# Turning the normalised x of an attention tile with a transposing DMA instead of TensorE

### Which function is being tuned?

```python
def attn(x_q, c, W_Q, b_Q, W_K, b_K, W_V, b_V, W_O, b_O):     # 16 heads of 32
    Q = (x_q @ W_Q + b_Q).reshape(B, L, H, dk).transpose(0, 2, 1, 3)
    K = (c @ W_K + b_K).reshape(B, S, H, dk).transpose(0, 2, 1, 3)
    V = (c @ W_V + b_V).reshape(B, S, H, dk).transpose(0, 2, 1, 3)
    scores = jnp.einsum('bhld,bhsd->bhls', Q, K) / jnp.sqrt(jnp.float32(dk))
    ctx = jnp.einsum('bhls,bhsd->bhld', jax.nn.softmax(scores, axis=-1), V)
    return ctx.transpose(0, 2, 1, 3).reshape(B, L, H * dk) @ W_O + b_O

def ffn(x, Wq, routers, leaf_values, Wout_w, Wout_b):
    gate = jax.nn.sigmoid((x @ Wq.T) @ routers.T)             # 255 gates
    return (leaf_probs(gate) @ leaf_values) @ Wout_w.T + Wout_b   # 256 leaves

x = x + attn(layernorm(x), ctx, ...)
x = x + ffn(layernorm(x), ...)
```

### Which lines change?

The eight TensorE transposes of a tile and ScalarE's copy of them out of PSUM are gone. SyncE issues one transposing DMA a tile instead, from `xnh` to `xT`; that of tile t+2 stands behind the store of query tile t and ahead of its three reloads. `xnh` has two buffers now, for which the query bias moves to a tensor of its own. The loads of x from the third block of four tiles on, and of two weights of the second layer, are issued from ScalarE's queue in the bodies of tiles 0 to 3, and no longer from SyncE's. The query tiles' stores and reloads are otherwise the same.

```diff
-        bq_s = xnh[:, 1, 0, :]
-        ones16 = xnh[:, 1, 1, 0:P]
+        bias_room = sb("bias_room", [P, D + P], F16)
+        bq_s = bias_room[:, 0:D]
+        ones16 = bias_room[:, D:D + P]
...
+        def turned(i, par):
+
+            return 8 * (i - par) + 16
...
+            def turn_x(i, par):
+
+                wait(sp, xnl_done, i + 1)
+                sp.sem_inc(x_go, 1)
+                sp.dma_start_transpose(xT[:, par].rearrange("p (c t) -> p c t", t=P),
+                                       xnh[:, par].rearrange("p a n -> p (a n)")).then_inc(xT_in[par], 16)
+
+            def stack_queries(t, par, turn=True):
 
                 wait(sp, ql_done, t + 1)
                 sp.dma_start(q_rows[par], qh[:]).then_inc(q_out, 16)
+                if turn:
+                    turn_x(t + 2, par)
                 wait(sp, q_out, 16 * t + 16)
                 for at, a in enumerate((0, 1, 0)):
                     sp.dma_start(qs[rows_of(at), par].rearrange("p r g t -> p r (g t)"),
...
+            turn_x(0, 0)
             sp.dma_start(k_rows, khl[:].rearrange("p a c s -> p a (c s)")).then_inc(k_out, 16)
             sp.wait_ge(k_out, 16)
...
-            for t in range(2):
-                stack_queries(t, t)
+            turn_x(1, 1)
+            stack_queries(0, 0)
...
-            for t in range(2, 5):
-                for q in range(2 * t - 2, 2 * t):
-                    sp.dma_start(xs[:, q * XQ * D:(q + 1) * XQ * D], x_v[q]).then_inc(x_in[q], 16)
-                stack_queries(t, t % 2)
-            sp.dma_start(wout_f[:], chunked(WoutT)).then_inc(wout_in, 16)
-            sp.dma_start(lf_f[:], chunked(leafvT)).then_inc(lf_in, 16)
-            stack_queries(5, 1)
-            with sp.Fori(3, NT // 2) as j:
+            stack_queries(1, 1)
+            with sp.Fori(1, NT // 2 - 1) as j:
                 for par in range(2):
                     stack_queries(2 * j + par, par)
+            for t in range(NT - 2, NT):
+                stack_queries(t, t % 2, turn=False)
...
-            def x_T(i, par):
-                wait(pe, xnh_done, i + 1)
-                wait(pe, xnl_done, i + 1)
...
-                for a in range(2):
-                    for k in range(KC):
-                        at = (a * KC + k) * P
-                        mm = nc.tensor.transpose(xT_bank[:, at:at + P], xnh[:, 0, a, k * P:(k + 1) * P], ident16[:])
-                mm.then_inc(xT_mm, 1)
...
             def q_chunks(i, par, ms):
                 if ms[0] == 0:
-                    wait(pe, xT_ready, i + 1)
+                    wait(pe, xT_in[par], turned(i, par))
...
-            def x_high(i):
+            def x_high(i, par):
                 wait(act, xn_done, i + 1)
-                wait(act, xT_mm, i)
-                nc.scalar.activation(xnh[:, 0, 0, :], xn[:, 0, :], ACT.Copy).then_inc(xnh_done, 1)
-
-            def x_T_out(i, par):
-                wait(act, xT_mm, i + 1)
-                wait(act, q_mm, i - 1)
-                nc.scalar.activation(xT[:, par, :].bitcast(F32), xT_bank.bitcast(F32), ACT.Copy).then_inc(xT_ready, 1)
+                wait(act, xT_in[par], turned(i - 2, par))
+                nc.scalar.activation(xnh[:, par, 0, :], xn[:, 0, :], ACT.Copy).then_inc(xnh_done, 1)
+
+            def more_x(q):
+
+                act.dma_start(xs[:, q * XQ * D:(q + 1) * XQ * D], x_v[q]).then_inc(x_in[q], 16)
...
+                    if isinstance(i, int) and i in (0, 1, 2) and g in (1, 3):
+                        more_x(2 * i + 2 + g // 2)
+                    if isinstance(i, int) and (i, g) == (3, 1):
+                        act.dma_start(wout_f[:], chunked(WoutT)).then_inc(wout_in, 16)
+                    if isinstance(i, int) and (i, g) == (3, 3):
+                        act.dma_start(lf_f[:], chunked(leafvT)).then_inc(lf_in, 16)
```

More of the change, by code:

```diff
@@ L170, in build @@
         k_out, q_out, ks_in = sem("k_out"), sem("q_out"), sem("ks_in")
+        x_go = sem("x_go")
+        xT_in = [sem("xT_in0"), sem("xT_in1")]
         qs_in = [sem("qs_in0"), sem("qs_in1")]
@@ L175, in build @@
             "stats_done", "aggr_done", "veps_done", "rstd_done", "xn_done", "xnh_done", "xnl_done", "xb_done"))
-        xT_mm, xT_ready, q_mm, qh_done, ql_done = (sem(n) for n in (
-            "xT_mm", "xT_ready", "q_mm", "qh_done", "ql_done"))
+        q_mm, qh_done, ql_done = (sem(n) for n in ("q_mm", "qh_done", "ql_done"))
         s_mm, max_done, sub_done, exp_done, pT_mm, pTh_done, pTl_done, pv_mm = (sem(n) for n in (
@@ L227, in max_room @@
                     bank[:, 0, GS:GS + 160], bank[:, 7, 0:256])[n]
-        xT_bank = bank[:, 0, :].bitcast(F16)
         q_bank = bank[:, 6, :]
@@ L309, in by_head @@
                 return rows[:, a].rearrange("(r p) n -> p r n", p=DK)
-            def stack_queries(t, par):
+            def turn_x(i, par):
[4 more added lines that the diff above has]
+            def stack_queries(t, par, turn=True):
                 wait(sp, ql_done, t + 1)
                 sp.dma_start(q_rows[par], qh[:]).then_inc(q_out, 16)
+                if turn:
+                    turn_x(t + 2, par)
                 wait(sp, q_out, 16 * t + 16)
@@ L427, in scores @@
                 wait(pe, sub_done, n - 1)
[L428 to L431, removed]
                 if isinstance(i, int) and (i, g) == (TPB, 0):
@@ L570, in body @@
                         project(i - 2, [2, 3])
-                    if g == 1 and has(i, 3):
-                        x_T(i + 3, 1 - par)
                     if g == 1 and has(i, 2):
@@ L1129, in body @@
                         probs_high(i, g - 1)
-                    if g == 1 and has(i, 3):
-                        x_T_out(i + 3, 1 - par)
                     if has(i, 0):
@@ L1145, in body @@
                     if g == 3 and has(i, 4):
-                        x_high(i + 4)
+                        x_high(i + 4, par)
                     if isinstance(i, int) and (i, g) in ((0, 3), (1, 0), (1, 1), (1, 2)):
@@ L1235, in rstd_of, with x_low @@
                 nc.gpsimd.tensor_tensor(rstd[:, 0:1], veps[:, 0:1], mhalf[:, 0:1], ALU.pow).then_inc(rstd_done, 1)
-            def x_low(i):
+            def x_low(i, par):
                 wait(pool, xnh_done, i + 1)
-                nc.gpsimd.tensor_tensor(xnh[:, 0, 1, :], xn[:, 0, :], xnh[:, 0, 0, :], ALU.subtract).then_inc(xnl_done, 1)
+                nc.gpsimd.tensor_tensor(xnh[:, par, 1, :], xn[:, 0, :], xnh[:, par, 0, :], ALU.subtract).then_inc(xnl_done, 1)
             def x_bias(i):
@@ L1263, in body @@
                 if has(i, 4):
-                    x_low(i + 4)
+                    x_low(i + 4, par)
                 if isinstance(i, int) and i == -4:
```

### Where does the old version spend its time?

The page is one execution under the profiler, slowest core; times in us unless marked ns, Lnnn a source line. Parts: engine busy times, 40 slices in busy tenths (PEclk is TensorE's granted clock), DMA queues, the critical chain, the costliest instruction groups (busy, mean ns, idle before and its releaser), DMA issues.

```text
span 525.5 us, 15651 instructions
## 1 busy us (share of the span) xinstructions
PE 462.9 (88%) x5490; PEld 364.4 (69%) x5490; DVE 418.9 (80%) x978; ACT 308.8 (59%) x589; POOL 173.2 (33%) x278
## 2 busy tenths in 40 slices
PE   4589499899999999998999999987975888898894
PEld 4268478777888888886887887875544666666661
DVE  0857288788999989898889989878637899998974
ACT  1424386567677676686667667655626567556740
POOL 2342174334435435334444444512110111111100
PEclk9889789999999999999999999999989899999999
DMA  8941476521221221211221221221000012111123
GB/s 266 383 138 60 102 287 237 184 71 50 70 80 50 82 68 50 94 59 52 71 80 50 70 80 50 70 78 56 2 1 0 2 80 81 81 62 59 80 81 120
DMA packets 35264, 47.78 MB, mean 91 GB/s; under 512 B 8397, under 2 KB 24781, under 8 KB 34332
## 3 DMA queue, kind: packets, MB, share of 16 engines
q1 hardware_dynamic: 34936, 47.30, 26.4%
q10 hardware_dynamic: 292, 0.01, 0.0%
HBM read 29.89 MB, written 17.09 MB: 89 GB/s over the span
## 4 chain that ended last, share of the span: by engine, by line
PE 51%; DVE 18%; DMA 13%; issue 7%; ACT 6%; SPq 3%; POOL 1%; DVEq 0%; ACTq 0%
PE bank L492 11%; PE bank L516 10%; PE bank L450 7%; DMA wk_f<-q_rows 5%; DMA q_rows<-qh 5%; PE bank L663 5%; PE bank L633 4%; PE bank L464 4%; DVE wv_f L1008 3%; PE bank L437 2%; SPq L317 2%; DVE st L967 2%; DVE wk_f L982 2%; PE bank L480 2%; PE bank L505 2%
## 5 line engine op out<-in xcount | busy, mean ns | idle before, releaser
L492 PE MATMUL bank<-xT,wq_s 128*128 128x128 f16 x1536 | 102.8, 223 | 0.0
L492 PEld LDWEIGHTS bank<-xT,wq_s 128*128 128x128 f16 x1536 | 94.3, 100 | 0.0
L516 PE MATMUL bank<-wo_s,v_room 128*128 128x512 f16 x384 | 93.2, 379 | 0.7 <-ACT v_room L1101 0.7
L826 DVE TENSOR_REDUCE mx<-bank 128x4 f32<-128x308 f32 x128 | 60.6, 474 | 32.1 <-PE bank L437 29.6
L840 DVE TENSOR_TENSOR pT<-bank,pT 103x384 f16<-103x384 f32 x128 | 69.8, 545 | 16.1 <-ACT pT L1090 15.0
L1084 ACT ACTIVATE pr<-df,dq 128x308 f32<-128x308 f32 x128 | 70.5, 550 | 20.1 <-DVE df L834 19.3
L1090 ACT ACTIVATE pT<-bank 103x384 f16<-103x384 f32 x128 | 62.4, 488 | 33.3 <-PE bank L450 32.2
L450 PE MATMUL bank<-ident,pr 128*103 128x128 f32 x384 | 71.1, 294 | 10.8 <-ACT pr L1084 8.3
L1239 POOL TENSOR_TENSOR xnh<-xn,xnh 128x512 f16<-128x512 f32 x32 | 37.6, 1174 | 108.6 <-ACT xnh L1073 108.6
L1248 POOL TENSOR_TENSOR cxh<-cx,cxh 128x256 f16<-128x256 f32 x64 | 42.9, 670 | 76.4 <-ACT cxh L1096 76.4
L834 DVE TENSOR_TENSOR df<-bank,mx 128x308 f32<-128x308 f32 x128 | 60.3, 471 | 4.4
(11 more groups left out here) (111 smaller groups left out, 784.9 us busy)
## 6 DMA issues: line engine op xcount, KB each, us to landing
wk_f<-q_rows SPq DMA_DIRECT2D x96, 128.0 KB, 2.5
q_rows<-qh SPq DMA_DIRECT2D x32, 256.0 KB, 2.0
out_x<-wk_f SPq DMA_DIRECT2D x15, 512.0 KB, 2.6
xs<-in_x SPq DMA_DIRECT2D x7, 1024.0 KB, 6.8
wk_f<-in_W_K SPq DMA_DIRECT2D x4, 256.0 KB, 4.9
wq_f<-in_W_Q SPq DMA_DIRECT2D x1, 1024.0 KB, 8.6
xs<-in_x SPq DMA_DIRECT2D x2, 512.0 KB, 10.1
wv_f<-in_W_V SPq DMA_DIRECT2D x1, 1024.0 KB, 11.2
```

The costliest lines, as they stand in the source:

```text
L492: mm = nc.tensor.matmul(q_bank[:, m * P:(m + 1) * P], wq_s[:, w, k, m * P:(m + 1) * P], xT[:, par, at:at + P], start=False, stop=(n == 2 a ...
L516: mm = nc.tensor.matmul(out_bank, cxT[:, at:at + P], wo_s[:, w, k, :], start=(k == a == w == 0), stop=(k == KC - 1 and w == 1))
L826: nc.vector.tensor_reduce(mx[:, g % 2, :], s_of(g), AX_X, ALU.max).then_inc(max_done, 1)
```

### What were the times without the change?

| | |
|---|---|
| runs | 524.93, 534.01, 534.66 us |
| profiled execution | 527.3 us, span 525.5 us |
| busy | TensorE 462.9 us (88%), VectorE 418.9 (80%), ScalarE 308.8 (59%), GpSimd 173.2 (33%) |
| weight loads of TensorE | 364.4 us, overlapping its matmuls |
| chain that ended last | TensorE 51%, VectorE 18%, DMA 13%, issue 7%, ScalarE 6% |
| DMA | 47.78 MB, mean 91 GB/s |
| granted TensorE clock, mean | 0.977 of full speed |
| `qh` copy of ScalarE waiting for the reloads, 150 to 250 us | 9.8 us, 10 times |
| DMA, median from issue to landing | reload 2.5 us, store 2.0 us, 1 MB of x 6.8 us |

### Did it help?

The edit cost 6.4% of the run time.

The changed kernel took 559.49 us (558.73 to 560.81, four runs) beside 530.71 us for the kernel before: a ratio of 1.0636, 95% interval 1.058 to 1.0692. The loss of 28.8 us is twice the 14 us that were forecast. The page of the changed kernel (profiled execution 560.81 us): span, busy times, the small packets, and the chain that ended last.

What follows compares the result with a forecast made beforehand. The attention loop, about 9.7 us a tile, was taken as the bound, by TensorE and an equally long store-and-reload loop. Reload delays of 8 to 22 us, prologue 3 more and 3 back: about 14 over 527, so 541 us, range 513 to 580.

Steps and rivals of the forecast that it cites:

- 3 us back: Prologue: x loads no longer stand in front of stores in SyncE's queue, a gain of some 3 us.
- The second loop: Steady tiles: query copy, low half, store and reloads take 9.9 us, as long as TensorE's loop, with no removed work inside.
- few tenths of give: Steady tiles: the 4.3 us engine part of the second loop can shrink by perhaps 0.1 to 0.3 us.
- The expected 3 to 8 us: 28 steady tiles: gain expected from the removed transposes, out of 13 us, with the loop's DMA part unchanged.
- 8 to 22 us: 28 tiles: cost of the transposing DMA delaying reloads, 0.5 to 1 us each beyond the hidden part, less 0.2 give.
- 3 us more: Prologue: the first query tiles wait for a DMA instead of a TensorE transpose, costing some 3 us.
- The strongest way to the other side: Transposing DMA over before reloads need the engines, loop gives a few tenths: about 515 us; faster by over 2% had 0.30.

### Why the prediction had the sign right and the size wrong

The main cause of the slowdown is one that the prediction counted as a gain: the moment at which the x loads (and those of two weights) are issued. The changed kernel is 28.8 us slower (559.49 for 530.71). With the loads put back on SyncE's queue, behind the reloads, and the transposing DMA kept, it took 540.96 us; with the loads left on ScalarE's queue and only issued later, once the reloads had landed, 545.05 us. With the loads moved and no transposing DMA at all, the kernel before went from 531.41 to 540.63 us. The transposing DMA with the loads back cost 9.6 us over the kernel before, and 11.9 us (543.28) where the store of tile 1 had its old place as well. The other 8 to 10 us arise only where loads and transposing DMA are both there.

**The x loads, "3 us back".** This is the step that failed. The prediction saw that the loads would no longer stand ahead of stores in SyncE's queue. It didn't ask what else they would be in flight with. In the old order two loads of 1 MB followed the reloads and had landed or nearly so, after 5.0 to 7.9 us, when the next store was issued about 6 us behind them. In the new one ScalarE issues a load 0.6 us ahead of the store and another before it has landed. The store of 256 KB then takes 7.4 us to land, where the reloads had followed it after 2.9 us before. The reloads wait for the store, ScalarE's next query copy for the reloads, and everything behind ScalarE's copy in its program waits as well: 6.87 us of idling at one tile, with all engines still from 96 to 100 us. The two traces drift apart by 17.2 us in these five tiles. Putting the loads back recovers 18.5 us of time. The Trainium skill (DMA: Bandwidth & Descriptors, "Issuing engines are not separate DMA queues") says that DMAs from different engines run on the same 16 DMA engines and interleave. The traces agree: with only the loads moved to the other queue, this store took 5.7 us to land for 2.9.

**The clock.** TensorE was granted 0.80 of its full speed on average from 60 to 135 us, where it was 0.96 before, and 0.50 right after those 4 us of standstill. It came with the waits; what it added to them was not separated. It is part of why 256 matmuls fewer take no less busy time: the mean matmul of the output projection took 401 ns for 379. It isn't the whole reason, for in the ten steady tiles, with the clock at 1.00 in both traces, TensorE was busy 95.33 us for 97.02. That is 1.7 us less, where the transposes had held 4.5 us of the chain. The prediction left the clock out.

**The second loop.** The prediction held that TensorE, busy 98.31 of 100 us, was not alone in setting the pace, since ScalarE's query copy, VectorE's low half, the store and the reloads form a loop of the same 9.7 us, and the removed transposes aren't in it. The runs bear this out, and more so than stated. With the transposing DMA moved behind the reloads, the store-to-reload time was back at 2.03 us and TensorE's 0.45 us a tile still gone, yet a tile took 9.74 us for 9.71. The "few tenths of give" were worth nothing. What left TensorE came back as waiting: ScalarE's idle time before the query copy rose from 9.8 to 12.6 us in 100 us. The expected 3 to 8 us were zero. No run takes the transposes away without putting the DMA in; the reloads landed after 2.6 us for 2.5 beside it, so at most 0.1 us of a tile was taken back that way.

**The transposing DMA in the loop, "8 to 22 us".** The range held its cost, but not its reason. In the steady tiles nearly all of it hides behind the store: 2.27 us from store to reloads for 2.04, 9.87 us a tile for 9.71, so under 0.2 us a tile where 0.5 to 1 us beyond the hidden part was put down. That the total fell into the range is luck: the prediction had it paid in every tile, and most of it arises elsewhere, in the later start and in a few tiles whose store lands late. With the x loads back at their old place the store-to-reload time in tiles 2 to 4 was 4.0 to 4.1 us instead of 2.8 to 3.5, and in tiles 19 and 20 it was 4.0 to 4.1 us instead of 2.0 to 2.3. Placing the transposing DMA behind the reloads changed nothing that can be told apart (542.99 for 540.96 us, with intervals of 0.7% either way). A theory that its place between store and reloads was the price fell with that.

Its traffic isn't needed for a late store either. With it behind the reloads, the store of tile 19 took 4.7 us although no transposing DMA was in flight and the DMA engines were next to idle for the last 3 of them. In the kernel before, which has none, the store of tile 29 took 4.1 us. An instruction DMA was in flight in each of these cases, and in every other one from tile 7 to 30 in which the store took over 2.5 us, in all eight traces. But the store of tile 20 with the transposing DMA behind the reloads had one beside it too and took 2.04 us. Whether the instruction DMA is what delays these stores, and why it meets more of them in the kernels with the transposing DMA, was not tested. What the 10 us are made of stays open so far.

**The prologue, "3 us more".** The first store was 2.0 us later, about as said. The store of tile 1 was moved behind the values' loads and issued 14.2 us late, which looked like a loss in the trace; with the old order put back and nothing else the kernel took 564.28 us, not less.

The forecast of 541 us stood on a base of 527 us, the profiled execution, where the median of the kernel before is 530.7. That the kernel with the loads put back took 540.96 us is thus no support for the sum: it lacks the loads' new place, and its steady tiles cost a fraction of what the sum charges them.

The strongest way to the other side, 515 us, asked that the transposing DMA be over before the reloads need the engines. In the steady part that was almost so, but the other half, that the loop would give where TensorE did, was not.

### What carries over to other kernels?

When a transfer changes its queue, ask which transfers it will be in flight with. Here a large load that fills slack was best placed right behind the last link of the store-and-reload chain, and its moment counted for more than the engine that issues it. And before work is taken off the busiest engine, look for another loop of the same length: if an engine that isn't full waits for the same DMA in every tile, the freed time turns into more of that wait.

### What did the runs show of the hardware?

- A transposing DMA of 256 KB within SBUF (128 rows of 1,024 float16) takes 1.3 us of SyncE's queue to issue and 3.0 us to land in quiet tiles; a plain store of that size to DRAM 0.34 us and about 2.0 us. 32 of them add 33,792 packets under 512 bytes (42,189 for 8,397), 1,056 each.
- Its share of the DMA engines: in 100 us with about ten tiles the share went from 0.21 to 0.35, so some 1.4 us of all 16 engines a tile, against 2.0 us for the 640 KB of store and reloads. By the byte that is 1.7 times as much. The Trainium skill (Advanced Engine Details and Errata, "X-Bar Transpose (TRN2)") has such DMAs as fast as regular ones; for this size and layout the measurement says otherwise.
- One load of 1 MB on the other queue, issued 0.6 us ahead, and a second behind it made a plain store's landing 5.7 us, where the same tile had 2.9 in the kernel before and quiet tiles have 2.0; with the transposing DMA behind the store it was 7.4 us.
- A plain store of 256 KB can land after 4.1 to 4.7 us although the DMA engines are next to idle for most of that time, with one instruction DMA (16 KB) in flight (kernel before, tile 29; transposing DMA behind the reloads, tile 19). That the one causes the other is not shown.
